# Graph attention with residual norm: an early adjacency load, a stack copy issued from two queues, and a v piece and x pieces in other places of the opening

## The chip, the cores and the metric

The kernel runs on one core of one Trainium2 chip. The metric is the device time of one execution in microseconds; the median of three runs of the kernel before is 732.16 (731.5 to 732.19).

## What is computed

x has 32 blocks of 256 rows of 384 numbers, and each block has its own 256 x 256 mask `adj`. Six heads of 64 features attend over the 256 keys of a block, a projection and the residual follow, and a layer norm without scale ends it:

```python
q = _heads(seq_inputs @ Wq + bq)
k = _heads(seq_inputs @ Wk + bk)
v = _heads(seq_inputs @ Wv + bv)
scores = jnp.einsum('bhqd,bhkd->bhqk', q, k) / np.sqrt(HEAD_SIZE)
bias = jnp.where(graph_mask, 0.0, NEG)[:, None]
probs = jax.nn.softmax(scores + bias, axis=-1)
ctx = jnp.einsum('bhqk,bhkd->bhqd', probs, v)
ctx = ctx.transpose(0, 2, 1, 3).reshape(seq_inputs.shape[0], seq_inputs.shape[1], H)
return ctx @ Wf + bf
...
x = _layernorm(x + _L0_gnn_ref(...), axis=-1)
```

All of it is float32; the large products are made from a high and a low part of each operand.

## The kernel before

The work goes in 16 pairs of blocks (a pair is 512 rows, held as 4 row tiles `t`). The 384 features are 3 chunks `c` of 128, so a chunk holds two heads. A pair has 6 units `u`: unit 2c + g is the two heads of chunk c on block g of the pair.

Of each pair there are pieces: an `x` piece turns a chunk of x (four transposes into one PSUM bank, then a high part by ScalarE and a low part by VectorE), a `q` or `k` piece is a projection of one chunk (nine matmuls; ScalarE adds the bias for the high part in `take`, line 469, VectorE makes the low part in `take`, line 596), a `v` piece is nine matmuls for one row tile and one copy by ScalarE, an `o` piece the last projection. The chunk's q and k, in high and low parts, lie in `qk_flat`, with two slots that take turns (`flat_slot`, line 271). From there `stack_heads` (line 297) copies them by DMA into `qk_stack`, in which each head has its halves one above the other: per head one DMA of 64 partitions x 3 x 2 KB (384 KB) and three of 128 KB, thus eight DMAs and 1.57 MB for a chunk. They count on `stacked[c]`; the scores of a chunk (line 689) wait until all eight have landed. ScalarE's copy of a q piece also waits for an earlier stack, so that a slot of `qk_flat` is not written while it is read: q0 and q1 of a pair wait for chunk 1 and chunk 2 of the pair before, q2 for chunk 0 of its own pair.

For a unit TensorE makes the scores of two heads, VectorE adds the mask and takes the extreme, ScalarE takes the exponential and its sum, VectorE inverts the sums, POOL scales the probabilities (`scale_probs`, line 368), TensorE turns them (`turn_probs`, line 709), ScalarE copies them (`copy_turned`, line 448), and TensorE multiplies by v (`times_v`, line 721), for two units at a time. In its program POOL makes the mask of the next pair behind the scaling of units 0 and 1 (`build_mask`, line 359); the first half waits for that pair's adjacency.

The order is written out by hand. For each unit a row of a table (`WORK`, and for the first two turns `WORK_FIRST`, line 90, and `WORK_SECOND`, line 98) lists in three columns which pieces TensorE makes: behind the scores, behind the turning of the unit before, and behind the product with v. An entry is (kind, how many pairs ahead, piece, PSUM bank); `make_next` (line 782) waits until the piece that held the bank has been taken out. ScalarE and VectorE take the pieces in the same columns, in their own programs between the exponentials and masks. What is made before the first turn stands in `FIRST` (line 120): three x pieces, then q0, k0, q1, k1 and v0 of pair 0.

SP issues nearly all DMAs, in this order: x of pair 0, the weights, the adjacency of pair 0, the row `bf`, the stack of chunk 0, x of pair 1, the stack of chunk 1, the last weight, then in the first turn the stack of chunk 2, x of pair 2, the adjacency of pair 1 (line 321), and the stacks of pair 1, each as soon as its q and k are ready. ScalarE issues the first weight and the biases at the start (lines 522 and 524).

Of the kernel before, what the change touches and what calls it, by code (L numbers as in the profile page):

```python
# [49 lines left out]
def wait(eng, sem, value):  # L50

    if value > 0:
        eng.wait_ge(sem, value)


def graph_attention(nc, x, adj, wq, bq, wk, bk, wv, bv, wf, bf, out):
# [3 lines left out]
    C = D // P  # L60
# [27 lines left out]
    ]  # L88

    WORK_FIRST = [  # L90
# [6 lines left out]
    ]  # L97
    WORK_SECOND = [
# [6 lines left out]
    ]  # L105
    WORK_BEFORE_LAST = WORK[:3] + [
        ([("v", 1, 1, 0)], [], []),
# [10 lines left out]
    ]  # L118

    FIRST = [("x", 0, 5), ("x", 1, 6), ("x", 2, 7), ("q", 0, 0), ("k", 0, 1), ("q", 1, 2), ("k", 1, 0), ("v", 0, 1)]  # L120
    FIRST_X = FIRST[:C]

    LAST_BANKS = (0, 5, 6, 7)
# [4 lines left out]
    def work(i, u, at):  # L128

        special = {0: WORK_FIRST, 1: WORK_SECOND, PAIRS - 2: WORK_BEFORE_LAST, PAIRS - 1: WORK_LAST}  # L130
        for kind, ahead, n, bank in special.get(i.n, WORK)[u][at]:
# [4 lines left out]
    def turns(turn):  # L136

        for n in range(PAIRS):
            turn(Pair(n))

    with ExitStack() as ctx:
# [6 lines left out]
        def sem(name):  # L148
            return ctx.enter_context(nc.semaphore(name))
# [69 lines left out]
        qk_ready = sem("qk_ready")  # L219
        stacked = [sem(f"stacked{n}") for n in range(C)]  # L220
# [31 lines left out]
        halves = [slice(h * HD, (h + 1) * HD) for h in range(2)]  # L252

        STACK_DMAS = 8
        flat_words, stack_words = qk_flat[:].bitcast(F32), qk_stack[:].bitcast(F32)

        def stack_count(j):

            return j.count(16 * STACK_DMAS, 16 * STACK_DMAS)
# [11 lines left out]
        def flat_slot(j, n):  # L271

            return (j.par + n) % 2
# [6 lines left out]
        @block.sync  # L280
        def _(sp):
            def load_x(j):

                wait(sp, x_turned, j.plus(-2).count(C, C))
                sp.dma_start(x_raw[:, j.par], x_rows[j.n]).then_inc(x_loaded[j.par], 16)

            def load_adj(j):

                wait(sp, mask_built, j.plus(-2).count(2, 2))
                sp.dma_start(adj_raw[:, j.par], adj_rows[j.n]).then_inc(adj_loaded[j.par], 16)  # L290

            def load_resid(j):

                wait(sp, y_ready, j.plus(-1).count(T, T))
                sp.dma_start(resid[:], x_rows[j.n]).then_inc(resid_loaded, 16)

            def stack_heads(j, c):


                wait(sp, qk_ready, j.count(2 * C, 2 * c + 2))  # L300
                wait(sp, scores_done, j.plus(-1).count(2 * UNITS, 2 * (2 * c + 2)))
                slot = flat_slot(j, c)
                for h in range(2):
                    d, other = halves[h], halves[1 - h]
                    sp.dma_start(stack_words[d, c, h], flat_words[d, slot, 0:3]).then_inc(stacked[c], 16)  # L305
                    sp.dma_start(stack_words[other, c, h, 0], flat_words[d, slot, 3]).then_inc(stacked[c], 16)  # L306
                    sp.dma_start(stack_words[other, c, h, 1], flat_words[d, slot, 2]).then_inc(stacked[c], 16)  # L307
                    sp.dma_start(stack_words[other, c, h, 2], flat_words[d, slot, 1]).then_inc(stacked[c], 16)

            def store(j):  # L310

                wait(sp, normed, j.count(T, T))
                sp.dma_start(out_rows[j.n], y_sb[:, j.par]).then_inc(out_stored[j.par], 16)

            def turn(i):
                if i.n == 0:
                    stack_heads(i, 2)
                if i.n + 2 < PAIRS:
                    load_x(i.plus(2))
                if i.n + 1 < PAIRS:  # L320
                    load_adj(i.plus(1))
                    stack_heads(i.plus(1), 0)
                    if i.n >= 1:
                        load_resid(i.plus(-1))
                    stack_heads(i.plus(1), 1)
                if i.n >= 2:
                    store(i.plus(-2))
                if i.n + 1 < PAIRS:
                    stack_heads(i.plus(1), 2)

            for n in range(2):
                half = slice(n * QT, (n + 1) * QT)
                sp.dma_start(x_raw[:, 0, half], x_rows[0][:, half]).then_inc(first_x_loaded[n], 16)
            sp.dma_start(w_raw[WK], weights[WK]).then_inc(w_loaded[WK], 16)
            sp.dma_start(w_raw[WV], weights[WV]).then_inc(w_loaded[WV], 16)
            load_adj(Pair(0))
            sp.dma_start(bf_row[:], bf.partition_broadcast(P)).then_inc(bias_loaded, 16)
            stack_heads(Pair(0), 0)
            load_x(Pair(1))
            stack_heads(Pair(0), 1)  # L340

            sp.wait_ge(w_ready[WK], 1)
            sp.dma_start(w_raw[WF], weights[WF]).then_inc(w_loaded[WF], 16)

            sp.wait_ge(w_ready[WV], 1)
            turns(turn)
            last = Pair(PAIRS - 1)
            store(last.plus(-1))
            for t in range(T):

                sp.wait_ge(normed, last.count(T, t + 1))
                sp.dma_start(out_rows[PAIRS - 1][:, t], y_sb[:, last.par, t]).then_inc(last_stored, 16)
            for par in range(2):
                sp.wait_ge(out_stored[par], 16 * (PAIRS // 2 - par))
            sp.wait_ge(last_stored, 16 * T)
# [78 lines left out]
        def _(act):  # L434
# [34 lines left out]
            def take(kind, j, n, bank):  # L469
                if kind == "x":  # L470
                    act.wait_ge(x_turned, j.count(C, n + 1))
                    nc.scalar.copy(xt_high[:, n], proj_bank[bank][:]).then_inc(xt_high_ready, 1)  # L472
                elif kind in "qk":
                    act.wait_ge(qk_done, j.count(2 * C, 2 * n + "qk".index(kind) + 1))
                    if kind == "q":

                        if n < 2:
                            wait(act, stacked[n + 1], stack_count(j.plus(-1)))
                        else:
                            act.wait_ge(stacked[0], stack_count(j))  # L480
                    part, column = (0, bq_col) if kind == "q" else (2, bk_col)
                    nc.scalar.activation(qk_flat[:, flat_slot(j, n), part], proj_bank[bank][:], ACT.Identity,  # L482
                                         bias=column[:, n:n + 1]).then_inc(qk_high_ready, 1)
                elif kind == "v":
                    act.wait_ge(v_done, j.count(T, n + 1))
                    nc.scalar.copy(v_sb[:, j.par, n], proj_bank[bank][:, 0:D]).then_inc(v_ready, 1)
# [41 lines left out]
            split_weight(WK)  # L528
            split_weight(WV)
            act.wait_ge(bias_cols_ready, 1)  # L530
            for kind, n, bank in FIRST[C:]:
                take(kind, Pair(0), n, bank)
            turns(turn)
            copy_turned(Pair(PAIRS - 1), UNITS - 1)
# [4 lines left out]
        def _(dve):  # L539
# [122 lines left out]
            dve.wait_ge(bias_cols_ready, 1)  # L662
            for kind, n, bank in FIRST[C:]:
                take(kind, Pair(0), n, bank)
# [14 lines left out]
        def _(pe):  # L679
# [102 lines left out]
            def make_next(pieces):  # L782
                for kind, j, n, bank in pieces:

                    if bank in held:
                        pe.wait_ge(*emptied(*held[bank]))
                    if (kind, j.n, n) == ("v", 0, 0):
                        pe.wait_ge(w_ready[WV], 1)
                    make(kind, j, n, bank)
                    held[bank] = (kind, j, n)  # L790
# [25 lines left out]
            for t in range(T):  # L816
# [9 lines left out]
                bias_turned, 1)  # L826
            make_next((kind, Pair(0), n, bank) for kind, n, bank in FIRST[C:])
            turns(turn)
# [63 lines left out]
```

## Time and profile before

| what | value |
|---|---|
| median of three runs | 732.16 us |
| the profiled execution's own time | 732.88 us |
| its span | 731.1 us |
| TensorE matmul busy | 707.3 us, 97% of the span |
| ScalarE busy | 444.7 us, 61% |
| VectorE busy | 391.1 us, 53% |
| POOL busy | 291.6 us, 40% |
| share of TensorE in the chain that ended last | 91% |

PE is TensorE, PEld its weight load, DVE VectorE, ACT ScalarE, POOL GpSimd, SP the engine that issues most DMAs; a q behind the name is the engine's queue of instructions such as DMA issues. The span is shorter than the time by what lies around it (1.8 us). A wait names the engine and line whose work ended last before the waiting instruction could start. The granted clock (PEclk) is a share of TensorE's full 2.4 GHz; 0.50 is 1.2 GHz.

### The profile page before, as it was taken

What the parts mean: (1) busy time and instruction counts of PE and PEld (TensorE: products, weight loads), DVE (VectorE), ACT (ScalarE), POOL (GpSimd) and SP (SyncE); (2) the same over time, 40 slices, a digit from 0 to 9 for tenths busy, and PEclk for the clock granted to TensorE, in tenths of its full rate; (3) what the DMA queues carried; (4) which work ended last, traced back from release to release, by engine and by line L of the source; (5) the groups of instructions that cost most, each with busy time, mean ns of one, the idle gap of its engine ahead of it and who ended that gap; (6) DMA issues with size and microseconds to landing.
All of it is one profiled execution on the core that took longest, in us unless ns stands there. A gap on an engine that the chain in (4) does not pass through costs nothing.

```text
span 731.1 us, 13305 instructions
## 1 busy us (share of the span) xinstructions
PE 707.3 (97%) x4533; PEld 613.4 (84%) x4533; DVE 391.1 (53%) x1318; ACT 444.7 (61%) x1221; POOL 291.6 (40%) x522
## 2 busy tenths in 40 slices
PE   8659999999999999999999999999999999999995
PEld 7648788888898888888888888888889888888884
DVE  4225444645564655456555554665556465546576
ACT  4346766575665656566666565757566565656662
POOL 2122333343434434334352534334343443434662
PEclk9889999999999999999999999999999999999998
DMA  6967696577577766766677487757757766666502
GB/s 184 225 134 168 144 208 146 132 169 183 131 191 171 169 177 147 185 153 180 153 176 191 116 191 177 187 131 170 185 129 191 172 165 179 146 142 154 130 30 100
DMA packets 65349, 117.20 MB, mean 160 GB/s; under 512 B 15481, under 2 KB 40706, under 8 KB 65282
## 3 DMA queue, kind: packets, MB, share of 16 engines
q1 hardware_dynamic: 64864, 115.77, 66.1%
q8 instruction: 36, 0.59, 0.3%
q10 hardware_dynamic: 418, 0.59, 0.2%
q14 instruction: 31, 0.25, 0.1%
HBM read 28.25 MB, written 12.58 MB: 56 GB/s over the span
## 4 chain that ended last, share of the span: by engine, by line
PE 91%; ACT 2%; SPq 2%; DVE 2%; DMA 2%; POOL 1%; issue 1%; POOLq 0%; DVEq 0%
PE proj_bank L686 51%; PE score_bank L704 13%; PE ctx_bank L734 12%; PE turned_bank L717 11%; PE proj_bank L747 3%; DMA adj_raw<-in_adj_dram 1%; ACT probs L445 1%; SPq L307 1%; PE turned_bank L815 1%; DVE stats L622 1%; DMA qk_stack<-qk_flat 0%; PE score_bank L840 0%; POOL probs L374 0%; SPq L306 0%; SPq L305 0%
## 5 line engine op out<-in xcount | busy, mean ns | idle before, releaser
L374 POOL TENSOR_SCALAR probs<-probs,inv_col 128x256 f32<-128x256 f32 x384 | 184.8, 502 | 387.2 <-DVE inv_col L568 387.0
L445 ACT ACTIVATE probs<-probs,low_col 128x256 f32<-128x256 f32 x384 | 192.2, 502 | 130.3 <-DVE low_col L560 130.2
L560 DVE CUSTOM_DVE_ANT_0 probs<-score_bank,mask 128x256 f32<-128x256 f32 x384 | 139.6, 419 | 36.5 <-PE score_bank L704 36.4
L605 DVE SCALAR_TENSOR_TENSOR qk_flat<-proj_bank,bias_cols,qk_flat 128x512 fp32r<-128x512 f32 x95 | 70.9, 746 | 109.3 <-ACT qk_flat L482 109.3
L704 PEld LDWEIGHTS score_bank<-qk_stack 128*128 128x128 f32 x768 | 101.9, 190 | 18.5 <-issue 12.3
L704 PE MATMUL score_bank<-qk_stack 128*128 128x256 f32 x768 | 111.5, 288 | 5.6 <-DMA qk_stack<-qk_flat 5.6
L717 PE MATMUL turned_bank<-ident,probs 128*128 128x128 f32 x768 | 100.8, 274 | 7.2 <-POOL probs L374 7.1
L454 ACT COPY probs_t<-turned_bank 128x512 f32<-128x512 f32 x192 | 101.3, 578 | 8.5 <-PE turned_bank L717 8.5
L717 PEld LDWEIGHTS turned_bank<-ident,probs 128*128 128x128 f32 x768 | 89.6, 141 | 15.2 <-POOL probs L374 8.3
L734 PE MATMUL ctx_bank<-probs_t,v_sb 128*64 128x256 f32 x760 | 92.6, 385 | 0.0
L482 ACT ACTIVATE qk_flat<-proj_bank,bias_cols 128x512 fp32r<-128x512 f32 x95 | 64.9, 683 | 39.7 <-PE proj_bank L686 38.5
L686 PE MATMUL proj_bank<-xt_high,w_high 128*128 128x512 f32 x285 | 87.5, 414 | 0.8 <-ACT xt_high L472 0.8
L572 DVE SCALAR_TENSOR_TENSOR ctx_low<-ctx_bank,bias_cols,ctx_high 128x512 fp32r<-128x512 f32 x47 | 35.3, 750 | 89.2 <-ACT ctx_high L458 89.2
L686 PE MATMUL proj_bank<-xt_high,w_low 128*128 128x512 f32 x285 | 81.3, 394 | 0.0
L686 PE MATMUL proj_bank<-xt_low,w_high 128*128 128x512 f32 x285 | 80.9, 392 | 0.0
L734 PEld LDWEIGHTS ctx_bank<-probs_t,v_sb 128*64 128x64 f32 x760 | 50.3, 136 | 31.3 <-issue 10.7
L445 ACT ACTIVATION_READ_ACCUMULATOR probs<-probs,low_col 128x1 f32 x384 | 72.4, 188 | 0.0
L458 ACT ACTIVATE ctx_high<-ctx_bank,bias_cols 128x512 fp32r<-128x512 f32 x47 | 32.4, 689 | 56.9 <-PE ctx_bank L734 56.9
L686 PE MATMUL proj_bank<-w_high,xt_high 128*128 128x384 f32 x192 | 65.9, 343 | 0.0
L686 PE MATMUL proj_bank<-w_high,xt_low 128*128 128x384 f32 x192 | 64.7, 337 | 0.0
L686 PE MATMUL proj_bank<-w_low,xt_high 128*128 128x384 f32 x192 | 64.4, 335 | 0.0
L686 PEld LDWEIGHTS proj_bank<-xt_low,w_high 128*128 128x128 f32 x285 | 54.0, 190 | 12.1
(78 smaller groups left out, 946.5 us busy)
## 6 DMA issues: line engine op xcount, KB each, us to landing
qk_stack<-qk_flat SPq DMA_DIRECT2D x96, 384.0 KB, 4.0
qk_stack<-qk_flat SPq DMA_DIRECT2D x288, 128.0 KB, 3.9
x_raw<-in_x_dram SPq DMA_DIRECT2D x15, 768.0 KB, 5.6
out_dram<-y_sb SPq DMA_DIRECT2D x15, 768.0 KB, 3.4
resid<-in_x_dram SPq DMA_DIRECT2D x14, 768.0 KB, 5.1
adj_raw<-in_adj_dram SPq DMA_DIRECT2D x16, 128.0 KB, 4.9
x_raw<-in_x_dram SPq DMA_DIRECT2D x2, 384.0 KB, 4.9
out_dram<-y_sb SPq DMA_DIRECT2D x4, 192.0 KB, 1.9
```

The source lines that it names most:

```text
L374: nc.gpsimd.tensor_scalar(tile, tile, inv_col[:, at:at + 1], 1.0, ALU.mult, ALU.mult).then_inc(scaled, 1)
L445: nc.scalar.activation(tile, tile, ACT.Exp, bias=low_col[:, at:at + 1], scale=-1.0, accum_out=sum_col[:, at:at + 1]).then_inc(exp_done, 1)
L454: nc.scalar.copy(probs_t[:, turned_slot(i, u), h], turned_bank[h][:]).then_inc(pt_ready, 1)
L458: nc.scalar.activation(ctx_high[:, i.par, c], ctx_bank[:], ACT.Identity, bias=bv_col[:, c:c + 1]).then_inc(ctx_high_ready, 1)
L482: nc.scalar.activation(qk_flat[:, flat_slot(j, n), part], proj_bank[bank][:], ACT.Identity, bias=column[:, n:n + 1]).then_inc(qk_high_read ...
L560: nc.vector.tensor_tensor_reduce(out=probs[:, u % 2, k], in0=score_bank[(2 * u + h) % 3][:, q * S:(q + 1) * S], in1=mask[:, i.par, (u % 2) ...
L572: nc.vector.scalar_tensor_tensor(out=ctx_low[:, i.par, c], in0=ctx_bank[:], scalar=bv_col[:, c:c + 1], in1=ctx_high[:, i.par, c].bitcast(F ...
L605: nc.vector.scalar_tensor_tensor(out=qk_flat[:, slot, low], in0=proj_bank[bank][:], scalar=column[:, n:n + 1], in1=qk_flat[:, slot, high]. ...
L686: last = nc.tensor.matmul(bank_ap, stationary, moving, start=(n == 0), stop=(n == len(terms) - 1))
L704: mm = nc.tensor.matmul(banks[h][:, q * S:(q + 1) * S], qk_stack[:, c, h, 0, rows], qk_stack[:, c, h, part, keys], start=part == 1, stop=p ...
L717: mm = nc.tensor.transpose(turned_bank[h][:, at:at + P], probs[:, u % 2, h * QT + q, k * P:(k + 1) * P], ident[:])
L734: mm = nc.tensor.matmul(bank[d, g * S:(g + 1) * S], v_sb[:, i.par, g * QT + k, feats], probs_t[:, turned_slot(i, u), h, k * S:(k + 1) * S] ...
```

## The change

The adjacency of pair 1 is loaded behind the row `bf`, before the stack of chunk 0, and no longer in the first turn. SP issues only the first head's four DMAs of the first stack; ScalarE issues the second head's four, after it has taken q0 and k0 and has waited until k0's low part is ready, and before it takes q1. The second v piece of pair 0 is made at the end of `FIRST`, in the bank of q1, instead of behind k2 in the first unit. In the first two turns the three x pieces of the next pair stand in three columns instead of two in the first and one in the third, and banks 0 and 1 are swapped in the entries behind them.

```diff
     WORK_FIRST = [
-        ([("q", 0, 2, 0)], [("k", 0, 2, 1)], [("v", 0, 1, 0)]),
-        ([("v", 0, 2, 1), ("v", 0, 3, 0), ("x", 1, 0, 1), ("x", 1, 1, 0)], [], [("x", 1, 2, 1)]),
+        ([("q", 0, 2, 0)], [("k", 0, 2, 1)], []),
+        ([("v", 0, 2, 0), ("v", 0, 3, 1), ("x", 1, 0, 0)], [("x", 1, 1, 1)], [("x", 1, 2, 0)]),
+        ([("q", 1, 0, 1)], [("k", 1, 0, 0)], []),
+        ([("q", 1, 1, 1)], [("k", 1, 1, 0)], []),
+        ([("q", 1, 2, 1)], [("k", 1, 2, 0)], [("v", 1, 0, 1)]),
+        ([("v", 1, 1, 0)], [("v", 1, 2, 1)], []),
+    ]
+    WORK_SECOND = [
+        ([("v", 0, 3, 0), ("x", 1, 0, 1)], [("x", 1, 1, 0)], [("x", 1, 2, 1)]),
         ([("q", 1, 0, 0)], [("k", 1, 0, 1)], []),
         ([("q", 1, 1, 0)], [("k", 1, 1, 1)], []),
-        ([("q", 1, 2, 0)], [("k", 1, 2, 1)], [("v", 1, 0, 0)]),
-        ([("v", 1, 1, 1)], [("v", 1, 2, 0)], []),
-    ]
-    WORK_SECOND = [
-        ([("v", 0, 3, 1), ("x", 1, 0, 0), ("x", 1, 1, 1)], [], [("x", 1, 2, 0)]),
-        ([("q", 1, 0, 1)], [("k", 1, 0, 0)], []),
-        ([("q", 1, 1, 1)], [("k", 1, 1, 0)], []),
-        ([("v", 1, 0, 1)], [("v", 1, 1, 0)], []),
-        ([("q", 1, 2, 1)], [("k", 1, 2, 0)], [("v", 1, 2, 1)]),
-        ([("v", 1, 3, 0), ("x", 2, 0, 1), ("x", 2, 1, 0)], [], [("x", 2, 2, 1), ("o", -1, 0, 0)]),
+        ([("v", 1, 0, 0)], [("v", 1, 1, 1)], []),
+        ([("q", 1, 2, 0)], [("k", 1, 2, 1)], [("v", 1, 2, 0)]),
+        ([("v", 1, 3, 1), ("x", 2, 0, 0)], [("x", 2, 1, 1)], [("x", 2, 2, 0), ("o", -1, 0, 1)]),
     ]
...
-    FIRST = [("x", 0, 5), ("x", 1, 6), ("x", 2, 7), ("q", 0, 0), ("k", 0, 1), ("q", 1, 2), ("k", 1, 0), ("v", 0, 1)]
+    FIRST = [("x", 0, 5), ("x", 1, 6), ("x", 2, 7), ("q", 0, 0), ("k", 0, 1), ("q", 1, 2), ("k", 1, 0), ("v", 0, 1), ("v", 1, 2)]
...
-            def stack_heads(j, c):
+            def stack_heads(j, c, heads=range(2)):
...
-                for h in range(2):
+                for h in heads:
...
                 if i.n + 1 < PAIRS:
-                    load_adj(i.plus(1))
+                    if i.n:
+                        load_adj(i.plus(1))
                     stack_heads(i.plus(1), 0)
...
             sp.dma_start(bf_row[:], bf.partition_broadcast(P)).then_inc(bias_loaded, 16)
-            stack_heads(Pair(0), 0)
+            load_adj(Pair(1))
+
+            stack_heads(Pair(0), 0, (0,))
             load_x(Pair(1))
             stack_heads(Pair(0), 1)
...
-            for kind, n, bank in FIRST[C:]:
+            for kind, n, bank in FIRST[C:C + 2]:
+                take(kind, Pair(0), n, bank)
+
+            act.wait_ge(qk_ready, 2)
+            d, other = halves[1], halves[0]
+            act.dma_start(stack_words[d, 0, 1], flat_words[d, 0, 0:3]).then_inc(stacked[0], 16)
+            act.dma_start(stack_words[other, 0, 1, 0], flat_words[d, 0, 3]).then_inc(stacked[0], 16)
+            act.dma_start(stack_words[other, 0, 1, 1], flat_words[d, 0, 2]).then_inc(stacked[0], 16)
+            act.dma_start(stack_words[other, 0, 1, 2], flat_words[d, 0, 1]).then_inc(stacked[0], 16)
+            for kind, n, bank in FIRST[C + 2:]:
                 take(kind, Pair(0), n, bank)
```

## Rows read from the trace of the kernel before

**Rows 1.** Waits of TensorE over the whole span: us in total, times, longest.

```profile
PE turned_bank L717 <- POOL probs L374: 7.1, 1, 7.1
...
PE score_bank L704 <- DMA qk_stack<-qk_flat: 5.6, 1, 5.6
...
PE proj_bank L686 <- ACT xt_high L472: 0.8, 2, 0.4
...
PE proj_bank L747 <- ACT v_sb L486: 0.8, 1, 0.8
```

**Rows 2.** Stretches: busy PE, PEld, DVE, ACT, POOL; clock, DMA share, GB/s.

```profile
150.00:195.00 45.00, 45.00 (x298) 38.91 (x293) 24.14 (x82) 28.09 (x77) 19.53 (x35) 1.00 0.71 171
```

**Rows 3.** Chain of waits, first hole: start, us, what.

```profile
14.70 0.52 SPq L305
...
20.97 3.40 DMA qk_stack<-qk_flat
...
24.41 2.08 PE score_bank L704 x8
```

**Rows 4.** Stretches of the opening, columns as above.

```profile
10.50:15.00 4.50, 4.50 (x21) 3.73 (x20) 2.61 (x3) 2.09 (x3) 3.49 (x3) 1.00 0.00 1
...
15.30:18.50 3.20, 3.20 (x18) 2.89 (x16) 1.25 (x2) 1.32 (x2) 0.14 (x1) 1.00 0.82 159
...
18.50:20.60 2.10, 0.33 (x2) 0.01 (x1) 0.25 (x1) 0.48 (x1) 0.00 (x0) 1.00 1.08 249
...
20.60:24.40 3.80, 0.00 (x0) 0.00 (x0) 0.00 (x0) 0.00 (x0) 0.00 (x0) 0.91 0.94 172
...
23.90:30.30 6.40, 5.89 (x18) 5.02 (x19) 1.47 (x8) 1.58 (x6) 0.00 (x0) 0.50 1.02 244
...
47.60:51.60 4.00, 0.02 (x1) 0.02 (x1) 0.00 (x0) 0.00 (x0) 1.63 (x4) 0.50 0.14 36
```

**Rows 5.** Chain of waits, second hole and behind it.

```profile
42.03 7.78 DMA adj_raw<-in_adj_dram
...
49.88 0.62 POOL mask L365
...
51.58 2.02 PE turned_bank L717 x8
...
53.60 2.53 PE proj_bank L686 x9
...
56.13 0.95 PE score_bank L704 x8
...
65.15 2.07 PE proj_bank L686 x9
...
67.22 0.87 PE turned_bank L717 x8
...
68.10 3.64 PE proj_bank L686 x18
```

**Rows 6.** Timeline of ScalarE and VectorE, the halves of k1.

```profile
17.28 0.69 ACT L482 ACTIVATE qk_flat<-proj_bank,bias_cols 128x512 fp32r<-128x512 f32 x1 [1.35 <-PE proj_bank L686]
...
18.00 0.75 DVE L605 SCALAR_TENSOR_TENSOR qk_flat<-proj_bank,bias_cols,qk_flat 128x512 fp32r<-128x512 f32 x1 [1.29 <-ACT qk_flat L482]
```

**Rows 7.** Timeline, chunk 1's first scores and unit 1's inversion.

```profile
40.52 1.20 PE L704 MATMUL score_bank<-qk_stack 128*128 128x256 f32 x8
...
41.10 0.18 DVE L568 RECIPROCAL inv_col<-sum_col 128x4 f32<-128x4 f32 x1 [0.30 <-ACT probs L445]
```

**Rows 8.** DMAs by line: last of chunk 1's stack, x of pair 2.

```profile
L308 SPq DMA_DIRECT2D qk_stack<-qk_flat x1: 1055/1055/1055, 29.2 to 29.2; - x1
...
DMA to landing us min/median/max: 8.4/8.4/8.4
...
L285 SPq DMA_DIRECT2D x_raw<-in_x_dram x1: 586/586/586, 41.4 to 41.4; - x1
...
DMA to landing us min/median/max: 8.0/8.0/8.0
```

## The prediction

> **What bounds the kernel now.** I read the waits of TensorE over the whole span first, because TensorE is busy for 97% of it. It waits at few places, and the two long ones are single events: 7.1 us for POOL's scaled probabilities and 5.6 us for the stacked q and k; three short ones around x pieces come to 1.6 us [rows 1]. Then the stretches of 45 us: in a typical one TensorE is busy for 45.00 of 45.00 us at a granted clock of 1.00 [rows 2]. So a microsecond that the opening loses is lost at the end, and one that it regains should be kept.
>
> The chain of waits through the opening shows the first hole [rows 3]. SP begins to issue the eight DMAs of chunk 0's stack at 14.70 and reaches the eighth at 20.97; the last lands at 24.37, and the scores start at 24.41. Of these 9.7 us the issue of eight DMAs takes 6.9 (14.70 to 20.97 and 0.6 for the eighth) and the last landing 3.4. The stretches of the opening [rows 4] show what else the hole costs: TensorE does nothing from 20.60 to 24.40, the granted clock falls, and it is 0.50 from 23.90 to 30.30, that is 1.2 instead of 2.4 GHz. So the first eight score matmuls take 2.08 us [rows 3], against 0.95 later [rows 5].
>
> The chain through the second hole [rows 5]: pair 1's adjacency is issued at 42.03, in SP's order behind all of pair 0's stacks, and lands 7.78 us later. POOL has the mask of pair 1 in its program ahead of the scaling of unit 1, so it stands at the mask until 49.88, and the turning of unit 1 starts only at 51.58, at half clock (the clock is 0.50 in 47.60 to 51.60 [rows 4]).
>
> **The change, part by part.**
>
> *Second adjacency early.* It is issued behind the bias row, around 5 us, ten microseconds before SP needs its queue for the stack. The DMA engines move next to nothing from 10.50 to 15.00, and 128 KB even at the 172 GB/s of the stack's stretch are 0.76 us [rows 4], in a gap of 4.5. I take no cost. POOL's mask then follows the scaling of unit 0 without a wait. Gained in the second hole: 7.1 us of waiting [rows 1], 1.15 of the turning (2.02 against 0.87 at full clock) and 0.46 of the k piece behind it (2.53 against 2.07 for q pieces of the same nine matmuls) [rows 5]. That is **8.7 us**.
>
> *Odd-head stack from ScalarE's queue.* SP's own four end after half of today's 6.9 us, at 14.7 + 3.4, about 18.0 [rows 3]. ScalarE waits for k's low half (14.7) and issues the other four at the same time, also some 3.3 us by SP's pace. Behind them on ScalarE stand the copies of q1, k1, v0 and v1: q1 moves from 15.2 to 18.0, k1's from 17.28 to 18.7, and with VectorE's half behind it (0.75) [rows 6] pair 0's chunk 1 is ready at 20.3 instead of 18.75. SP begins that stack at 22.25 today, after pair 1's x, so it begins no later. When does chunk 0 land? By issue alone, 18.0 + 3.4 = 21.4; if nothing is gained, 24.4. Between them stands the DMA rate: while both heads' copies overlap (18.50 to 20.60) 249 GB/s are moved, against 159 and 172 beside it [rows 4]. 1.57 MB at 249 from 15.3 are 21.6; pair 1's x, which SP now issues at 18.1, takes a share. I take **22.4**, nearer the overlapped row.
>
> The Trainium skill, "DMA: Bandwidth & Descriptors", section "Queues, rings and completion order", says that SP and ACT each have rings on the same 16 engines, but no descriptor generator of their own, and a later section says that a second issuer saves only issue time, usually small beside the transfer. If that bounds it, chunk 0 lands at 24.4 as before, and the sum is the first rival's. The rows put issue at 6.9 of 9.7 us, so here it is not small.
>
> *Second v piece ahead.* Its nine matmuls (3.64 - 2.07 = 1.57 us [rows 5]) leave the road behind the first scores and run in the hole, once q1's bank is empty (ScalarE 18.7, VectorE 19.5): 19.5 to 21.1. TensorE is then idle for 0.7 and about 1.3 us instead of 5.6, and I expect the clock to stay at 1.00.
>
> *x pieces apart and swapped banks.* The x piece behind the turning no longer waits for its bank, but its copy on ScalarE comes behind the copy of the turned probabilities, and the next q piece waits for it instead. In turn 1 that gives 0.75 (the 0.8 at line 747 [rows 1]) and takes most of it back: 0.1 net, between 0 and 0.75.
>
> *What is late next.* After the first scores TensorE has, at full clock, scores 0.95, q and k 4.15, scores 0.95, two v pieces 3.15, three x pieces about 1.3, turning 0.87 and some short waits: 11.7 us, so it reaches chunk 1's scores at 34.1. But the DMA engines are already saturated: chunk 1's last DMA, issued at 29.2, takes 8.4 us to 37.6 [rows 8], 13.2 us after chunk 0. The x and the stack in between are the same bytes, so I set chunk 1 at 22.4 + 13.2 = 35.6. Today's scores there start at 40.52 [rows 7]; the gain at this point is **4.9 us**, and the two waits of q pieces for x, 0.8 us [rows 1], vanish behind this stall: **0.8**.
>
> Pair 1's x (41.4 + 8.0 = 49.4 [rows 8]) lands 11.8 us after chunk 1, so at 47.4. Everything on TensorE is by now 14.4 us early, so pair 1's first stack is issued from 43.3 into a queue that is full till 47.4; its 1.57 MB at 210 GB/s (between 172 and 249 [rows 4]) take 7.5 us behind that, so 54.9. ScalarE's copy of q2 waits for this stack; q2 ends on TensorE at 67.22 - 14.4 = 52.8 and k2, behind the turning, at 55.7 [rows 5]. The bank that the next v piece wants is empty at 54.9 + 0.7 + 0.75 = 56.4: a new wait of about 0.8 us, between 0 and 3. **Minus 0.8.** Behind the waiting copy on ScalarE stands the last exp of unit 4, which POOL needs only for the turning after the next scores.
>
> **Sum:** 4.9 + 8.7 + 0.8 - 0.8 + 0.1 = 13.7, rounded down to 13.6. The profiled execution took 732.88 (span 731.1), the median is 732.16, 0.7 lower; both lose 13.6: 719.3 and **718.6 us**.
>
> **Rivals.**
>
> *One generator for two queues.* ScalarE and SP then finish their issues at 21.6 together, ScalarE copies q1 and k1 so late that chunk 1 is ready at 23.8, 1.55 us later than SP starts today, and chunk 1 lands at about 38.5. Gain 2.0 in the first hole, 8.7, 0.8 less 0.6 elsewhere: 10.9, 721.3 us. For it: DMA share is already 0.94 to 1.08 after 18.50 [rows 4]. Against it: the stretch of 249 GB/s.
>
> *The clock falls all the same.* TensorE does little between 18.8 and 22.4, and the clock is at 0.50 for the first scores again: about 3.5 us, of which 1.5 lie in the wait for chunk 1: 2 us less, 720.6. Against it: v1 lies in the hole.
>
> *The adjacency is not what holds POOL.* If another wait took its place, the 8.7 would stay away: about 727.3. Against it: nothing else in POOL's program stands between the scalings, and unit 1's sums are inverted at 41.10 [rows 7], well before POOL uses them.
>
> *Slower.* ScalarE's ring is served only behind all that SP's ring holds, pair 1's x, chunk 1 and the weights behind it, so that the odd heads land near 40. Each microsecond beyond 24.4 costs one; 8.7 is regained behind it, and 1.6 by v1 and about 1.1 of waits that vanish. It decides at about 24.4 + 11.4 = 35.8; at 40 the kernel takes 736.4. Against it: the weights on ScalarE's queue landed in the opening beside SP's loads.
>
> **How the numbers follow.** Forecast 0.66, one generator 0.16, clock 0.12, adjacency 0.02, slower 0.02, no net change by some mixture 0.02. Best bounds: chunk 0 at 21.4, chunk 1 never late (7.4), 8.7 and no new wait: 16.2 or more, 716. Worst of the likely: 4 us short of the forecast, by one rival with the 3 us wait: 722.6. So 716.0 to 722.6. A measurement of this kernel can tell about 0.2% (1.5 us) from no change; faster 0.96, same 0.02, slower 0.02.
>
> **What would show it.** Right: the first scores near 22.4 and 0.95 us long; no wait of TensorE for POOL; POOL's first mask of pair 1 directly behind its first scaling; a wait of one or two microseconds at the scores of chunk 1; a long wait of ScalarE at the copy of q2. Wrong: four issues on ScalarE of 7 us instead of 3.3, a clock of 0.50 at the first scores, or a wait for the stack of pair 1 of more than 3 us.

## The result, and the profile after

The changed kernel takes 720.5 us (median of four runs, 719.71 to 721.05), against 732.01 for the kernel before beside it: a ratio of 0.9843, 95% interval 0.9826 to 0.986. That is 11.5 us where 13.6 were forecast, inside the range. The profiled execution took 721.05 with a span of 719.1, so the spans differ by 12.0 us; the accounts below are made against that. Each experiment was timed beside the kernel before, whose median then lay between 731.81 and 733.34; so experiments are compared by their ratio to it.

The waits of TensorE in the changed kernel (us in total, times, longest) answer to [rows 1]:

```profile
PE ctx_bank L698 <- DVE qk_flat L617: 2.5, 1, 2.5
...
PE proj_bank L698 <- DVE xt_low L611: 1.0, 2, 0.7
...
PE proj_bank L759 <- DVE xt_low L611: 0.6, 1, 0.6
PE proj_bank L698 <- ACT xt_high L475: 0.4, 1, 0.4
```

The 7.1 us for POOL's probabilities are gone, and so is the long wait at the scores for the stack. A new wait of 2.5 us stands in the place of the latter: the v piece that was moved ahead waits for VectorE's half of q1, whose bank it uses. The waits for x have not vanished; they are 2.0 us in all.

The chain of waits of the changed kernel (start, us, what) answers to [rows 3, 5]. The first part is the first hole:

```profile
15.01 0.55 ACTq L539
...
15.59 1.26 ACTq L540
...
16.88 2.37 ACTq L541
...
19.27 0.81 ACTq L542
...
20.13 0.70 ACT qk_flat L485
...
20.85 0.76 DVE qk_flat L617
...
21.65 2.52 PE ctx_bank L698 x9
24.17 1.94 PE score_bank L716 x8
26.11 4.14 PE proj_bank L698 x18
30.25 0.95 PE score_bank L716 x8
...
37.86 0.70 DVE xt_low L611
...
38.61 2.35 PE proj_bank L698 x9
40.96 0.87 PE turned_bank L729 x8
41.83 2.09 PE proj_bank L698 x9
43.92 0.95 PE score_bank L716 x8
```

No DMA landing stands in this chain any more. ScalarE's four issues take from 15.01 to 20.08, 5.1 us; q1 is copied only behind them, the v piece starts at 21.65 and, at a falling clock, takes 2.52 us instead of 1.57. Yet the landing has not left the road. The timeline of TensorE's weight load (PEld) and of its matmuls, with the first scores of the change:

```profile
24.05 1.78 PEld L716 LDWEIGHTS score_bank<-qk_stack 128*128 128x128 f32 x8 [0.39 <-DMA qk_stack<-qk_flat]
...
24.05 2.06 PE L716 MATMUL score_bank<-qk_stack 128*128 128x256 f32 x8
...
30.09 1.11 PE L716 MATMUL score_bank<-qk_stack 128*128 128x256 f32 x8
```

The weight load of these scores waited 0.39 us for the stack, whose last DMA, the one issued at 19.27, landed 4.7 us later at 24.0. The end of the v piece in the chain, 24.17, is modelled; the first score matmul started at 24.05, and the last matmul of the v piece at 23.65, 0.32 behind the one before it. So the stack and the v piece were ready together, and the stack came last. Further on, the second hole is closed: turning and k piece run at full length of 0.87 and 2.09 us (2.02 and 2.53 before [rows 5]).

The stretches of the changed kernel (columns as in [rows 2]; the last figures are clock, DMA share and GB/s) show the clock:

```profile
15.00:20.00 5.00, 4.13 (x21) 3.38 (x19) 0.00 (x0) 0.00 (x0) 0.76 (x2) 1.00 0.79 167
...
22.00:23.00 1.00, 1.00 (x6) 0.99 (x5) 0.26 (x1) 0.00 (x0) 0.00 (x0) 0.78 1.01 254
23.00:26.00 3.00, 3.00 (x13) 2.61 (x13) 0.15 (x1) 0.48 (x1) 0.00 (x0) 0.50 1.02 299
...
26.00:30.00 4.00, 4.00 (x19) 3.28 (x19) 2.16 (x10) 2.76 (x9) 0.02 (x1) 1.00 1.06 208
```

The granted clock fell to 0.50 here too, but for some 3.4 us (0.78 in 22 to 23 is nearly half of it at 0.50, then 23 to 26) and not for the 6.4 and more of [rows 4]. And while both queues issue, from 15 to 20, 167 GB/s are moved, hardly more than the 159 of [rows 4]. Both stretches begin before the first bytes; without that time the kernel before moves 185 GB/s from 15.75 to 18.50 at a DMA share of 0.95, and the change 208 from 16.00 to 20.00 at 0.98. The DMA engines were nearly full with one queue already.

POOL's timeline in the changed kernel (start, us, what):

```profile
29.98 1.86 POOL L377 TENSOR_SCALAR probs<-probs,inv_col 128x256 f32<-128x256 f32 x4 [14.22 <-DVE inv_col L580]
31.92 0.62 POOL L368 TENSOR_SCALAR mask<-adj_raw 128x512 f32<-128x512 uint8 x1
```

The mask of pair 1 follows the first scaling without a wait. TensorE's timeline has the scores of unit 2, the row that answers to [rows 7]:

```profile
36.73 1.21 PE L716 MATMUL score_bank<-qk_stack 128*128 128x256 f32 x8
```

**Where the 12.0 us came from**, by the first matmul of each unit's scores in the timeline. To unit 2's scores 3.8 (40.52 to 36.73). From there to unit 3's scores 8.4 (15.45 before, 7.03 now). From unit 3 to unit 5 nothing (15.61, 15.56). From unit 5 to unit 2 of pair 1 a loss of 0.3 (20.84, 21.16). The rest of the kernel, 0.1.

### The profile page after: what moved, and what is told of

Its sections match the earlier page's. It is cut to its first block, busy times and chain, and to the rows that moved or that the text cites. A ratio compares the mean times of both kernels' runs of the same rounds, so it can differ in the third digit from the quotient of the medians.

```text
span 719.1 us, 13305 instructions
## 1 busy us (share of the span) xinstructions
PE 704.5 (98%) x4533; PEld 611.1 (85%) x4533; DVE 390.7 (54%) x1318; ACT 444.1 (62%) x1221; POOL 291.4 (41%) x522
## 4 chain that ended last, share of the span: by engine, by line
PE 92%; ACT 3%; DVE 2%; DMA 1%; ACTq 1%; issue 0%; POOL 0%; POOLq 0%; DVEq 0%; SPq 0%
PE proj_bank L698 53%; PE score_bank L716 13%; PE ctx_bank L746 12%; PE turned_bank L729 11%; PE proj_bank L759 2%; ACT probs L448 1%; DMA x_raw<-in_x_dram 1%; DVE stats L634 1%; ACT probs_t L457 1%; ACT xt_high L475 1%; PE score_bank L852 0%; PE ctx_bank L698 0%; ACTq L541 0%; POOL probs L377 0%; DVE xt_low L611 0%
## 5 line engine op out<-in xcount | busy, mean ns | idle before, releaser
L698 PE MATMUL proj_bank<-xt_high,w_high 128*128 128x512 f32 x285 | 85.9, 409 | 1.4 <-DVE xt_low L611 1.0
L746 PEld LDWEIGHTS ctx_bank<-probs_t,v_sb 128*64 128x64 f32 x760 | 50.3, 136 | 31.2 <-issue 10.7
L698 PEld LDWEIGHTS proj_bank<-xt_high,w_low 128*128 128x128 f32 x285 | 53.5, 188 | 11.9
```

The costliest lines, as they stand in the source:

```text
L698: last = nc.tensor.matmul(bank_ap, stationary, moving, start=(n == 0), stop=(n == len(terms) - 1))
L746: mm = nc.tensor.matmul(bank[d, g * S:(g + 1) * S], v_sb[:, i.par, g * QT + k, feats], probs_t[:, turned_slot(i, u), h, k * S:(k + 1) * S] ...
```

## The experiments

Two theories of the shortfall stood at the start. By the first, the stack is what is late: ScalarE's queue gives little, or other transfers take its share of the DMA engines. By the second, the clock is what costs: TensorE is idle for 2.5 us up to 21.65, and pays for it behind the hole. The table has all runs; the hole is counted from the first issue of chunk 0's stack to the landing of its last DMA, and the fifth column is the duration of the first eight score matmuls as the chain has it (1.2 at full clock, 2.1 at half).

| kernel | us | ratio to before (95%) | issue to landing | scores |
|---|---|---|---|---|
| before | 732.01 | 1 | 9.67 | 2.08 |
| the change | 720.5 | 0.9843 (0.9826 to 0.986) | 9.0 | 1.94 |
| e1 adjacency only | 723.66 | 0.9888 (0.9875 to 0.9902) | 9.6 | 2.08 |
| e2 SP issues all | 724.3 | 0.9897 (0.9884 to 0.9911) | 10.35 | 2.08 |
| e3 x together | 719.98 | 0.9845 (0.9831 to 0.9858) | 9.05 | 2.07 |
| e4 v1 back | 723.63 | 0.9888 (0.9874 to 0.9902) | 9.17 | 2.07 |
| e5 v1 at once | 724.05 | 0.9875 (0.9858 to 0.9893) | 10.1 | 2.08 |
| e6 x of pair 1 early | 720.64 | 0.9845 (0.9823 to 0.9868) | 8.65 | 1.71 |
| e7 hole filled, x early | 718.89 | 0.981 (0.9792 to 0.9827) | 9.7 | 1.21 |
| e8 hole filled, x not early | 721.19 | 0.9843 (0.9826 to 0.9859) | 10.7 | 1.22 |
| e9 as e7, SP issues all | 720.05 | 0.9838 (0.9823 to 0.9854) | 11.04 | 1.22 |
| e10 as e2, with 17 idle matmuls | 721.13 | 0.9853 (0.9838 to 0.9868) | 10.5 | 1.21 |
| e11 as e7, three x pieces at once | 716.78 | 0.9796 (0.9781 to 0.981) | 9.8 | 1.21 |
| e12 as e6, chunk 1 held back | 721.46 | 0.9842 (0.981 to 0.9875) | 8.93 | 1.71 |

### One part alone, or one part undone

**The adjacency alone**, put into the kernel before:

```diff
                 if i.n + 1 < PAIRS:
-                    load_adj(i.plus(1))
+                    if i.n:
+                        load_adj(i.plus(1))
...
+            load_adj(Pair(1))
             stack_heads(Pair(0), 0)
```

> The kernel before with pair 1's adjacency loaded early and nothing else. If the second hole was the adjacency alone and its 8.7 us (7.1 of waiting, 1.6 of half clock) come back whole: no wait of TensorE for POOL, first hole as before (scores near 24.4 at half clock), about 723.3 us. If another wait takes its place (the x copies on ScalarE, or the stack of pair 1 that then meets a queue not yet empty): 725 or more. If POOL was held by something else: 732.

It gave 1 - 0.9888 = 1.12% or 8.2 us, near the 8.7 forecast for that part, with no wait for POOL left. The rest of the change is thus worth 0.45%, 3.3 us.

**SP issues all eight DMAs** of the first stack again, the rest of the change kept:

```diff
-            stack_heads(Pair(0), 0, (0,))
+            stack_heads(Pair(0), 0)
...
-            act.wait_ge(qk_ready, 2)
-            d, other = halves[1], halves[0]
-            act.dma_start(stack_words[d, 0, 1], flat_words[d, 0, 0:3]).then_inc(stacked[0], 16)
...
```

> The changed kernel, but SP issues all eight DMAs of the first stack and ScalarE none. If the DMA engines' rate sets when chunk 0 lands, the second queue gave 0.7 us there and cost ScalarE 5.1: chunk 0 lands 9.7 us behind the first issue (about 24.5), q1 is copied at 15.5, v1 runs from 19.0 to 20.6 at full clock, TensorE then idles for 4 us, chunk 1 lands near 37.5, and the time is 721 to 722 (0.5 to 1.5 more than the change). If the second queue gave 2 us or more, as the prediction had it: 722.5 to 723.5. If ScalarE's blocking costs more than the queue gives: below 720.

All three expectations missed: it lost 0.54% (3.9 us) of the change's gain, more than the later landing explains (10.35 for 9.0). Its chain (columns as before) says why:

```profile
21.60 3.60 DMA qk_stack<-qk_flat
...
25.25 2.08 PE score_bank L707 x8
27.32 5.84 PE proj_bank L689 x18
33.17 0.95 PE score_bank L707 x8
```

With ScalarE free, q1 is copied early and the v piece runs from 18.8 to 20.5; TensorE is then idle for 4.7 us up to the scores, and the 18 matmuls behind them take 5.84 us instead of the change's 4.14. From the first issue to unit 1's scores it takes 18.3 us (14.85 to 33.17), the change 15.2 (15.01 to 30.25). So the v piece in the hole was not what kept the clock up; in the change it merely ran late, right ahead of the scores.

**The v piece back** behind k2:

```diff
-        ([("q", 0, 2, 0)], [("k", 0, 2, 1)], []),
+        ([("q", 0, 2, 0)], [("k", 0, 2, 1)], [("v", 0, 1, 2)]),
...
-    FIRST = [("x", 0, 5), ("x", 1, 6), ("x", 2, 7), ("q", 0, 0), ("k", 0, 1), ("q", 1, 2), ("k", 1, 0), ("v", 0, 1), ("v", 1, 2)]
+    FIRST = [("x", 0, 5), ("x", 1, 6), ("x", 2, 7), ("q", 0, 0), ("k", 0, 1), ("q", 1, 2), ("k", 1, 0), ("v", 0, 1)]
```

> The changed kernel with v1 of pair 0 made behind k2 in the first unit again (in bank 2). If v1 in the hole is worth its own 1.6 us and keeps nothing of the clock (the clock fell in the change too): scores at 24.0, half clock from there, unit 1's scores at about 33.5 instead of 30.2, 3.3 us later, and 723.5 to 724. If chunk 1's landing at 36.7 hides most of that: 721 to 722. If v1 in the hole is what delayed the first scores (24.17 against 23.97) and nothing more: 720.3.

As expected, 3.3 us of the gain go. The stack lands in the same time (9.17), but the first scores again take 2.07 us and the 18 matmuls 5.69, together 7.76 where the change takes 6.2 (24.05 to 30.25): 1.6 us more at half clock, beside the 1.57 of the v piece itself. The v piece (3.3) and ScalarE's queue (3.9) are each worth about all that the two give together (3.3): one without the other gives next to nothing.

**The x pieces together** again in the first two turns:

```diff
-        ([("v", 0, 2, 0), ("v", 0, 3, 1), ("x", 1, 0, 0)], [("x", 1, 1, 1)], [("x", 1, 2, 0)]),
+        ([("v", 0, 2, 0), ("v", 0, 3, 1), ("x", 1, 0, 0), ("x", 1, 1, 1)], [], [("x", 1, 2, 0)]),
...
```

> The changed kernel with the x pieces grouped as before (two in the first column, one in the third), banks as in the change. If the copies of x behind the copy of the turned probabilities are what made the q pieces wait (1.4 us of waits for x at line 698 and 0.6 at 759, against 0.8 and 0.8 before): 0.4 to 1.2 us faster than the change, 719.3 to 720.1, with the waits of q pieces back at 0.8 in all. If chunk 1's landing (36.65) sets the first of them anyway, at most 0.4 faster. If apart is better, as the prediction's 0.1 had it: the same or up to 0.7 slower.

The ratio is 0.9845 against 0.9843: no difference that can be told. The waits for x are as before, 0.8 and 0.8.

### What the first hole is made of

**The v piece at once**, in a bank that is free, so that it does not wait for ScalarE's copy of q1:

```diff
-    FIRST = [("x", 0, 5), ("x", 1, 6), ("x", 2, 7), ("q", 0, 0), ("k", 0, 1), ("q", 1, 2), ("k", 1, 0), ("v", 0, 1), ("v", 1, 2)]
+    FIRST = [("x", 0, 5), ("x", 1, 6), ("x", 2, 7), ("q", 0, 0), ("k", 0, 1), ("q", 1, 2), ("k", 1, 0), ("v", 0, 1), ("v", 1, 3)]
```

> The changed kernel with v1 made in a bank that is free (the first bank of the turned probabilities), so that it follows v0 at once and no longer waits for q1's copy behind ScalarE's DMAs. If v1 helps because TensorE works right up to the first scores (the half clock lasted 3.5 us in the change against 6.4 to 6.9 where the hole was last): v1 runs from 18.7 to 20.3, the hole is then whole again, the half clock lasts over 6 us, unit 1's scores come 1.5 to 2 us later, and the time is 721.5 to 722.5. If v1 anywhere in the hole is as good, as the prediction had it (earlier is better, and the clock stays): 719.5 to 720.5, with the first scores some 0.2 us earlier.

The direction was expected, not the size. It takes 724.05, against 720.64 for the next kernel (e6), which was timed with it and whose ratio is the change's. The timeline:

```profile
25.26 2.08 PE L716 MATMUL score_bank<-qk_stack 128*128 128x256 f32 x8 [4.46 <-DMA qk_stack<-qk_flat]
...
33.29 1.11 PE L716 MATMUL score_bank<-qk_stack 128*128 128x256 f32 x8
```

The stack landed 1.1 us later behind its first issue, and from the first scores to unit 1's scores it takes 8.0 us instead of 6.0 (24.05 to 30.09), since the half clock lasts nearly 7 us. So the wait of 2.5 us that the change has costs nothing and spares 2.0 at half clock: the same work, done later, leaves less idle time in one piece ahead of the scores.

**x of pair 1 early**, loaded ahead of the stack instead of behind it:

```diff
             load_adj(Pair(1))
+            load_x(Pair(1))
 
             stack_heads(Pair(0), 0, (0,))
-            load_x(Pair(1))
             stack_heads(Pair(0), 1)
```

> The changed kernel with x of pair 1 loaded at the start, behind the early adjacency, where the DMA engines move nothing from 10.5 to 15. If the engines' rate sets when chunks land: chunk 0 lands about 1 us earlier (0.28 MB of x no longer share the stretch up to 24), 8 us behind its first issue instead of 9.0, and chunk 1 3 us earlier, near 33.5; TensorE gains about 0.5 to 1 in all, as its own work then sets unit 2: 719.5 to 720. If a generator common to both queues sets it: chunk 0 lands 9.0 us behind as before and the time stays at 720.5. If the 768 KB delay the first loads: q and k of chunk 0 start later, above 721.

Chunk 1 now lands at 31.31 instead of 36.65, but unit 2's scores start 21.4 us behind the first issue (14.56 to 35.98) instead of 21.7, and the time is that of the change (0.9845). Unit 2's scores come 6.50 us behind unit 1's here (29.48 to 35.98), and 6.64 in the change (30.09 to 36.73). So in the change chunk 1 was just in time: its landing held unit 2's scores by some 0.1 us, and TensorE's own work set the rest, not the DMA rate.

**The hole filled**: the same, and all of v1, v2 and v3 in the hole, each in a bank of its own (x as in e3):

```diff
-        ([("v", 0, 2, 0), ("v", 0, 3, 1), ("x", 1, 0, 0)], [("x", 1, 1, 1)], [("x", 1, 2, 0)]),
+        ([("x", 1, 0, 0), ("x", 1, 1, 1)], [], [("x", 1, 2, 0)]),
...
-    FIRST = [("x", 0, 5), ("x", 1, 6), ("x", 2, 7), ("q", 0, 0), ("k", 0, 1), ("q", 1, 2), ("k", 1, 0), ("v", 0, 1), ("v", 1, 2)]
+    FIRST = [("x", 0, 5), ("x", 1, 6), ("x", 2, 7), ("q", 0, 0), ("k", 0, 1), ("q", 1, 2), ("k", 1, 0), ("v", 0, 1), ("v", 1, 3), ("v", 2, 4), ("v", 3, 2)]
```

> x of pair 1 early, the x pieces grouped as before, and v1, v2 and v3 all in the hole (in the first and second turned bank and in q1's bank). If idle time and half clock of the hole are what is left to gain: no gap over 1 us before the first scores, granted clock 1.00 throughout, scores near 23.5, unit 2's scores set by chunk 1 near 33.5, 716.5 to 717.5. If the clock falls anyway: 718 to 719. If chunk 1 still lands at 36.5: 719.5.

The timeline:

```profile
24.48 1.21 PE L716 MATMUL score_bank<-qk_stack 128*128 128x256 f32 x8 [0.94 <-DMA qk_stack<-qk_flat]
...
29.63 1.12 PE L716 MATMUL score_bank<-qk_stack 128*128 128x256 f32 x8
```

The granted clock stays at 1.00 throughout, the first scores take 1.21 us, unit 1's follow 5.15 us behind them, and TensorE waits 0.9 us for the stack. It is faster than e6, timed with it, 718.89 against 720.64. The longest wait on the road is now at the copies of x: the third x piece waits 1.1 us for its bank.

**v1 and v2 in the hole, x not early**:

```diff
-        ([("v", 0, 2, 0), ("v", 0, 3, 1), ("x", 1, 0, 0)], [("x", 1, 1, 1)], [("x", 1, 2, 0)]),
+        ([("v", 0, 3, 1), ("x", 1, 0, 0), ("x", 1, 1, 1)], [], [("x", 1, 2, 0)]),
...
-    FIRST = [("x", 0, 5), ("x", 1, 6), ("x", 2, 7), ("q", 0, 0), ("k", 0, 1), ("q", 1, 2), ("k", 1, 0), ("v", 0, 1), ("v", 1, 2)]
+    FIRST = [("x", 0, 5), ("x", 1, 6), ("x", 2, 7), ("q", 0, 0), ("k", 0, 1), ("q", 1, 2), ("k", 1, 0), ("v", 0, 1), ("v", 1, 3), ("v", 2, 2)]
```

> The changed kernel with v1 (at once, in a turned bank) and v2 (in q1's bank, where v1 stood) in the hole and the x pieces grouped as before, x of pair 1 loaded as in the change. If chunk 1's landing (36.3 to 36.7) sets unit 2's scores as soon as TensorE is earlier: at most 0.5 faster than the grouped version's 720.0, with a wait of 1 to 2 us for the stack at unit 2. If TensorE's work sets it: 1.6 us and some half clock faster, 717.5 to 718.5.

The clock stays at 1.00, but the stack takes 10.7 us, TensorE waits 2.1 us for it, and the ratio is that of the change. The first scores start 1.7 us later than the change's (25.75), unit 2's at the same time (36.77): what the clock and the second v piece gave, the later landing took.

### The price of the clock, and of the queue

**Idle matmuls in the hole**: e2, and behind its v piece 17 matmuls of the identity by itself into a bank that nobody reads.

```diff
             make_next((kind, Pair(0), n, bank) for kind, n, bank in FIRST[C:])
+            for _ in range(17):
+                nc.tensor.matmul(turned_bank[0][:, 0:P], ident[:], ident[:], start=True, stop=True)
             turns(turn)
```

> SP issues all eight DMAs, v1 follows v0, and 17 matmuls of the identity, whose result nobody reads, fill most of the 4.7 us in which TensorE idled in that version (724.3 us). Nothing that computes the output is changed. If the half clock behind the hole is what that version lost (18 matmuls of q2 and k2 took 5.84 us there, 4.14 in the change, the scores 2.08 instead of 1.0): granted clock 1.00 throughout, first scores at the same time behind the first issue, unit 1's scores 2 to 3 us sooner, 721.5 to 722.3. If the clock falls whatever TensorE does there, or the loss is only in the stack's landing: 724.

0.9853 against e2's 0.9897: 0.44% or 3.2 us by the medians, from matmuls that compute nothing; the profiled executions differ by 2.4 (spans of 721.9 and 719.5). Its chain:

```profile
21.40 3.99 DMA qk_stack<-qk_flat
...
25.43 1.21 PE score_bank L707 x8
26.64 4.10 PE proj_bank L689 x18
30.74 0.95 PE score_bank L707 x8
```

The stretches of e2, and behind them those of e10:

```profile
20.00:24.00 4.00, 0.54 (x4) 0.22 (x2) 0.00 (x0) 0.48 (x1) 0.00 (x0) 1.00 1.02 213
24.00:28.00 4.00, 2.75 (x11) 2.56 (x12) 0.95 (x5) 0.48 (x2) 0.00 (x0) 0.51 0.94 263
28.00:32.00 4.00, 4.00 (x13) 3.17 (x12) 0.64 (x5) 1.95 (x8) 0.00 (x0) 0.63 1.03 212
```

```profile
20.00:24.00 4.00, 4.00 (x37) 4.00 (x36) 0.00 (x0) 0.48 (x1) 0.00 (x0) 1.00 1.03 218
24.00:28.00 4.00, 2.93 (x19) 2.48 (x18) 1.45 (x8) 0.98 (x4) 0.00 (x0) 1.00 0.97 264
28.00:32.00 4.00, 4.00 (x24) 3.53 (x23) 1.35 (x5) 2.48 (x8) 1.53 (x4) 1.00 1.03 213
```

The scores start at the same time in both, 25.25 and 25.43; unit 1's scores start at 33.17 and 30.74, 2.4 us sooner, as expected. Nothing else that bears on it differs, so the second theory is shown for a hole that comes last, and with it the term that the forecast had put at nothing.

**The filled hole with SP issuing all eight**: e7, with the edit of e2.

```diff
-            stack_heads(Pair(0), 0, (0,))
             load_x(Pair(1))
+
+            stack_heads(Pair(0), 0)
             stack_heads(Pair(0), 1)
...
```

> The version with x early and v1, v2, v3 in the hole, but SP issues all eight DMAs of the first stack. If the second queue is worth at most 0.7 us of landing once nothing else hangs on it (chunk 0 landed 9.0 to 10.7 us behind its first issue with two queues, 9.6 to 10.4 with one), and ScalarE, no longer held for 5 us, gives v and q pieces sooner: within 0.7 us of the split version in the same call (its first call gave 718.9). If the split is worth what its removal cost from the change (3.8 us): 722 or more.

Less than 0.7 us was expected, since the change's second queue had shortened the stack by only 0.7. It lost 0.28% or 2 us (0.9838 against 0.981, with intervals that overlap by a hair). Its first scores start at 26.30 instead of 24.48, but 0.5 of these 1.8 us are a later first issue (15.22, 14.73). Counted from the first issue, they come 11.1 us behind it instead of 9.75: with the clock at 1.00 in both, some 1.3 us is the price of the queue itself in a filled hole, from one trace of each.

**All three x pieces at once**: e7, with the third x piece directly behind the first two, in bank 2.

```diff
-        ([("x", 1, 0, 0), ("x", 1, 1, 1)], [], [("x", 1, 2, 0)]),
+        ([("x", 1, 0, 0), ("x", 1, 1, 1), ("x", 1, 2, 2)], [], []),
```

> The version with the hole filled (718.9), with all three x pieces of pair 1 directly behind unit 1's scores, in three banks, so that ScalarE copies all three ahead of unit 1's last exponentials and the turned probabilities. If the x copies on ScalarE are what sets the first q piece of pair 1 there (it waited 0.4, and x2 waited 1.1 for its bank): 0.7 to 1.5 us faster, 717.4 to 718.2. If unit 1's exponentials, now later, set the turning instead: no difference.

716.78 us, or 0.9796, below the change's 0.9843 with intervals apart. Against e7's 0.981 that is 0.14% or 1.0 us, as much as was expected, but with intervals that overlap; the spans of the profiled executions, 715.9 and 715.0, differ by 0.9. This is the best kernel of the study. The wait of 1.1 us for the third x piece is gone; what is left at the opening is 1.0 for the stack and four short waits.

**Chunk 0 alone on the DMA engines**: e6, and SP does not issue chunk 1 until chunk 0 has landed.

```diff
+            load_x(Pair(1))
 
             stack_heads(Pair(0), 0, (0,))
-            load_x(Pair(1))
+            sp.wait_ge(stacked[0], stack_count(Pair(0)))
             stack_heads(Pair(0), 1)
```

> The changed kernel with x of pair 1 early, and SP waits until chunk 0's eight DMAs have landed before it issues chunk 1's, so that nothing shares the DMA engines with chunk 0. If what comes next on SP's queue is what held the first stack beyond the prediction's 7.4 us: chunk 0 lands 7.4 to 8.0 us behind its first issue (8.65 with x early alone, 9.0 in the change). If two queues move 1.57 MB in no less than about 8.6 us by themselves: 8.5 to 8.8 again. Chunk 1 starts 1.5 us later and lands near 32.5; the time is that of x early alone, 720 to 721.

The stack still takes 8.93 us, although nothing shares the engines. Its stretches:

```profile
15.00:16.00 1.00, 1.00 (x6) 0.84 (x5) 0.00 (x0) 0.00 (x0) 0.79 (x2) 1.00 0.00 2
16.00:23.00 7.00, 4.45 (x20) 3.86 (x19) 1.41 (x2) 1.64 (x3) 0.00 (x0) 0.86 1.00 225
23.00:24.10 1.10, 1.10 (x5) 1.10 (x4) 0.00 (x0) 0.00 (x0) 0.00 (x0) 0.50 0.07 15
```

One microsecond passes from the first issue to the first bytes, 1.57 MB (225 GB/s for 7.0 us) then move with the engines fully busy, all but some 16 KB of it by 23.0, and the last landing is seen at 23.94. So neither x nor chunk 1 holds the stack; the copies themselves do, at this rate. For the total this kernel has only two runs, and says little.

## Why the prediction was right, and where its sizes were wrong

*The second hole* was right in place, cause and nearly in size: 8.2 us by itself (e1), 8.7 forecast. The mask follows the first scaling, and the turning and the k piece are back at full clock.

*"Also some 3.3 us by SP's pace"*: wrong. ScalarE's four issues took 5.1, and SP's four 4.8 (15.01 to 19.83). Issued side by side, two queues each took half as long again: it is part of the rival of one generator, whose 6.9 for both was too much. q1's copy therefore began at 20.13 instead of 18.0, and the v piece at 21.65 instead of 19.5.

*"1.57 MB at 249 from 15.3"*, hence chunk 0 at 22.4: wrong, and it lands at 24.0 behind a first issue that came 0.3 later. It still releases the first scores, so these 1.6 us lie on the road. The 249 GB/s of [rows 4] were those of 2.1 us; e12 moved the stack at 225 over its whole length, starting at 16 and with some 0.9 from the end of those 7.0 us to the landing. Issue was no longer what held it. The rule of the Trainium skill, "DMA: Bandwidth & Descriptors", section "Issuing engines are not separate DMA queues", that a second issuer saves only the time to initiate, describes this hole better than the forecast did: the landing came 0.7 us sooner in the change. The trace agrees so far; in the filled hole the measured price of the queue is some 1.3 us at the first scores (e9), so there it is not small.

*"I expect the clock to stay at 1.00"*: wrong, and this is the step that failed outright. TensorE was idle for 2.5 us in one piece, and the clock fell. The v piece took 0.95 longer, but that lies ahead of the landing; the scores and the 18 matmuls took 0.9 more (6.04 us from the first scores to unit 1's, against 5.15 in e7). So it cost some 0.9 us on the road, where the rival said 2; how much it costs with a hole that comes last, e10 shows: 2.4 by the traces, 3.2 by the medians. The rival's sign came, a clock of 0.50 at the first scores, and its 720.6 is nearer to the 720.5 measured than the forecast's 718.6; but its size for the clock was twice too large, and it had the first scores at 22.4 as the forecast did, so that its time came out is luck too. Nor would the first scores have been 0.95 us long at full clock: they take 1.21 in e7, and the 0.95 of [rows 5] is that of scores which follow other matmuls directly.

*Unit 2's scores at 35.6* by chunk 1: the time is 36.73, mostly by another cause. The first scores started 1.6 us later than forecast (24.05 for 22.4), TensorE's road behind them took 12.7 instead of 11.7, and the 1.5 us of waiting for chunk 1 stayed away: 1.6 + 1.0 - 1.5 is 1.1 more, the difference of 4.9 and 3.8. That chunk 1 bounds by no more than some 0.1 us is shown by e6. So two errors of 2.6 us together met one of 1.5 the other way, and that the term came out near is in part luck.

*"The two waits of q pieces vanish"*, 0.8: wrong. They would have vanished behind a stall that did not come. In place of 1.6 us of waits around x pieces there are 2.0, and to put x apart is worth nothing that can be told (e3).

*The new wait for pair 1's stack*, minus 0.8: it did not come. From unit 3 to unit 5 the time is as before.

So: 1.1 short in the first hole, 1.1 short in the second with the waits behind it (8.4 for 9.5), 0.4 short in turn 1 (0.3 lost for 0.1 gained; two waits for x of 0.55 and 0.33 us in place of one of 0.75 are 0.1 of it, and the cause of the rest stays open) and 0.8 better where a wait was feared. That is 1.8 short of 13.7, 11.9 of the 12.0 us by which the spans differ; the last 0.1 is the rest of the kernel.

## What to carry to other kernels

When the engine that bounds a kernel waits for a DMA, count two prices: the wait, and the half clock that may follow it. Here the same piece of work in the hole paid at its end, right ahead of the waiting instruction; put at the beginning it left the clock to fall just as before (e5), while a filled hole kept it, even with matmuls that compute nothing (e10). And a load that depends on nothing should not stand in a queue behind stores and copies that do: moving one adjacency gave 8.2 of the 11.5 us.

## What was unexpected of the hardware

**An instruction load ahead of the last landing.** The stack's last landing is later in just those kernels in which one packet of the instruction queue begins to move from 18 to 22 us. The DMA queues of e2 in the stretch from 18 to 21 us (packets, MB, share of 16 engines), and then those of the change:

```profile
q1 hardware_dynamic: 293, 0.65, 98.7%
q8 instruction: 1, 0.02, 1.9%
```

```profile
q10 hardware_dynamic: 153, 0.52, 71.2%
q1 hardware_dynamic: 119, 0.18, 22.0%
```

1.9% of 16 engines in 3 us is one engine for 0.9 us. The packet is there in e2, e5, e7, e8, e9, e10 and e11. Of the kernels that issue from two queues, those with it take 9.7 to 10.7 us to the landing, and those without it by 22 us (the change, e3, e4, e6, e12) 8.65 to 9.17. Of those that issue from SP alone, it is 10.35 to 11.04 with it and 9.6 to 9.67 without. In e6 and e12 such a packet moves too, in the last stretch before the landing (22 to 23), and there the stack is not late. The kernels with the early packet are those in which TensorE goes on working through the early hole; that it reaches new code sooner is a guess. Nor was it tried by itself whether the packet delays the landing: it is a coincidence in all runs here, and would account for most of what e5 and e8 lost at the landing.

**The length of the half clock.** Where the hole came last, before the scores, the clock stayed at 0.50 for some 6.8 us (before, e1, e2, e4, e5). With the v piece late it was some 3.4 in the change, e3 and e6, but again 6.8 in e12 (from 21.1 to 27.9), whose v piece started at 21.7 as the change's did: there the clock had fallen before the v piece began, in the change only during it (after 22). So behind a hole of the same 2.5 us the half clock can last twice as long, and what decides it stays open.
